# Row sums of the later score stages: mask planes as weights, one-hots streamed, results stored per block and turned at the stage's end

## The edit

In the first score stage nothing changes. In the later ones the operands of the row sums change places: the mask planes are the weights (4 columns) and the one-hots stream (128 columns). Product k writes the four PSUM partitions from k % 4 * 32 on, so that four partial sums stand in four quarters of the partitions. ScalarE copies the bank to SBUF and stores 64 KB per block; at the stage's end one transfer reads all blocks' sums back, VectorE adds the four quarters, TensorE turns the four planes and VectorE copies them to `rs`.

```diff
--- before.py
+++ after.py
@@ -222,6 +222,9 @@
         yv_at = OHW // 4
         yv = [extra[:, yv_at + k * 512:yv_at + (k + 1) * 512] for k in range(3)]
         assert yv_at + 3 * 512 <= TS
+        row_sums_sb = sb("row_sums_sb", [P, P])
+        gathered_sums = planes[0:NB, 0:4 * (NPL + 1) * P]
+        plane_sums = planes[0:NB, 4 * (NPL + 1) * P:5 * (NPL + 1) * P]
         plb = sb("plb", [P, NPL * C], BF16)
         xg = sb("xg", [P, XT * C])
         ixb = sb("ixb", [P, XT], I32)
@@ -287,6 +290,7 @@
         p_d = nc.dram_tensor("p_planes", [NB, P, NPL * C], BF16, kind="Internal").ap()
         q_d = nc.dram_tensor("q_table", [NP, C], F32, kind="Internal").ap()
         xd_d = nc.dram_tensor("xd_table", [NP, C], F32, kind="Internal").ap()
+        rs_d = nc.dram_tensor("row_sums", [NB, P, P], F32, kind="Internal").ap()
         srow_d = nc.dram_tensor("slow_rows", [SLOW, XP * S], F32, kind="Internal").ap()
         scol_d = nc.dram_tensor("slow_cols", [SLOW, XP * S], I32, kind="Internal").ap()
         sprow_d = nc.dram_tensor("slow_global_rows", [SLOW, XP * S], I32, kind="Internal").ap()
@@ -374,6 +378,11 @@
         high_ps = sem("high_plane_in_psum")
         low_ready = sem("low_plane_ready")
         total_added = sem("total_added")
+        rs_out = sem("row_sums_out")
+        rs_in = sem("row_sums_in")
+        rs_added = sem("row_sum_planes_added")
+        rs_turned = sem("row_sums_turned")
+        rs_ready = sem("row_sums_ready")
         scalar_copied = sem("planes_copied_by_scalar")
         vector_copied = sem("planes_copied_by_vector")
         last_ix = sem("last_indices")
@@ -695,6 +704,10 @@
                     first_one_hots()
                 else:
                     edge_loads(l)
+                if not first:
+                    wait_alone(sp, rs_out, value(sp, l * (NB * 16) + 16))
+                    sp.dma_start(gathered_sums.rearrange("r (g n) -> r g n", g=4),
+                                 rs_d.rearrange("r (g l) n -> r g (l n)", g=4)[:, :, 0:(NPL + 1) * P]).then_inc(rs_in, 16)
                 slow_loads(l, l * 2, True)
                 if first:
                     for kind in KINDS:
@@ -907,6 +920,7 @@
 
         @block.scalar
         def _(act):
+            act.sem_inc(rs_out, 16)
             for i in range(3):
                 act.sem_inc(or_out[i], 16)
             act.sem_inc(xT_ready, 2)
@@ -1018,6 +1032,13 @@
                         wait_alone(act, turn_one_hots, t * NT + j + 1)
                         nc.scalar.copy(orr[:, k * P:(k + n) * P], turn_to(j)[:, 0:n * P], saturate=False).then_inc(or_made, 1)
 
+                def row_sums(n, t, R):
+                    wait_alone(act, rs_ps, value(act, n + 2))
+                    wait_alone(act, rs_out, value(act, n * 16 - (NB * 16 - 16)))
+                    nc.scalar.copy(row_sums_sb[:], sum_bank[:, 0:P]).then_inc(or_done, 1)
+                    wait_alone(act, or_done, value(act, t + 2))
+                    act.dma_start(rs_d[bass.ds(R, 1), :, :].rearrange("o p n -> (o p) n"), row_sums_sb[:]).then_inc(rs_out, 16)
+
                 def row_planes(t, R):
                     wait_alone(act, z_ps, t * NG + NG)
                     nc.scalar.copy(plb[:], p_all[:, bass.ds(R * (NPL * C), NPL * C)]).then_inc(pl_ready, 1)
@@ -1027,6 +1048,7 @@
                     indices(t, R)
                     if late:
                         sigmoid(value(act, n - 1))
+                        row_sums(value(act, n - 1), value(act, t - 1), value(act, R - 1))
 
                 def first_block_of_rows(t, n, R, late):
                     if late:
@@ -1045,6 +1067,8 @@
                 sigmoid(value(act, layer * NB + NB - 1))
                 if first:
                     turned_one_hots(NB - 1, range(NT - 2, NT))
+                else:
+                    row_sums(value(act, layer * NB + NB - 1), value(act, layer * (2 * NB) + NB - 1), NB - 1)
 
             def scale_rows(t, R):
 
@@ -1296,9 +1320,21 @@
                         for i in range(3):
                             wait_alone(pe, or_in[i], (t - NB) * 16 + 16)
                     for k in range(TT):
-                        mm = pe.matmul(sum_bank[:, 0:NPL + 1], orr[:, k * P:(k + 1) * P], mk_upper[:, k, :],
-                                       start=(k == 0), stop=(k == TT - 1), skip_group_check=first)
+                        if first:
+                            mm = pe.matmul(sum_bank[:, 0:NPL + 1], orr[:, k * P:(k + 1) * P], mk_upper[:, k, :],
+                                           start=(k == 0), stop=(k == TT - 1), skip_group_check=True)
+                        else:
+                            at = k % 4 * (P // 4)
+                            mm = pe.matmul(sum_bank[at:at + NPL + 1, 0:P], mk_upper[:, k, :], orr[:, k * P:(k + 1) * P],
+                                           start=(k < 4), stop=(k >= TT - 4), skip_group_check=True)
                     mm.then_inc(rs_ps, 1)
+
+                def turn_sums():
+                    wait_alone(pe, rs_added, layer)
+                    for pl in range(NPL + 1):
+                        mm = pe.transpose(banks[1][:, pl * NB:(pl + 1) * NB], plane_sums[:, pl * P:(pl + 1) * P],
+                                          ident[0:NB, 0:NB])
+                    mm.then_inc(rs_turned, 1)
 
                 def table_part(g, late):
                     if not late:
@@ -1356,6 +1392,8 @@
                     for j in range(TURNS_LATE, NT):
                         turn(NB - 1, j)
                 row_sums(value(pe, layer * NB + NB - 1), value(pe, layer * (2 * NB) + NB - 1))
+                if not first:
+                    turn_sums()
 
             def slow_edges(layer):
                 def tile(q, at, b):
@@ -1970,6 +2008,15 @@
                     v.tensor_copy(rs[:, bass.ds(R, 1), :].rearrange("p o c -> p (o c)"), sum_bank[:, 0:NPL + 1]
                                   ).then_inc(or_done, 1)
 
+                def gathered():
+                    wait_alone(dve, rs_in, value(dve, layer * 16))
+                    v.tensor_reduce(plane_sums, gathered_sums.rearrange("r (g n) -> r n g", g=4), AX_X,
+                                    ALU.add).then_inc(rs_added, 1)
+                    wait_alone(dve, rs_turned, layer)
+                    v.tensor_copy(rs[:], banks[1][:, 0:(NPL + 1) * NB].rearrange("p (l r) -> p r l", l=NPL + 1)
+                                  ).then_inc(rs_ready, 1)
+                    wait_alone(dve, rs_ready, layer)
+
                 def hidden(t, n, g):
                     w = len(GROUPS[g]) * C
                     wait_alone(dve, lg_done, n * NG + SLOT_FREE[g])
@@ -2002,8 +2049,6 @@
                     if late:
                         masks(value(dve, n - 1), value(dve, R - 1))
                     for g in range(NG):
-                        if g == 3 and late:
-                            sums(value(dve, n - 1), value(dve, R - 1))
                         hidden(t, n, g)
                         if g:
                             logits(t, g - 1)
@@ -2056,7 +2101,10 @@
                     over_rows(dve, layer * (2 * NB), layer * NB, block_of_rows)
                 n = value(dve, layer * NB + NB - 1)
                 masks(n, NB - 1)
-                sums(n, NB - 1)
+                if first:
+                    sums(n, NB - 1)
+                else:
+                    gathered()
 
             def one_hots_of_slow_tile(sl):
                 for k in range(XS):
```

## The program it belongs to

```python
for l in range(N_LAYERS):
    f1 = jax.nn.relu(x[row] @ nb_W[l] + nb_b[l])
    f2 = jax.nn.relu(x[col] @ self_W[l] + self_b[l])
    h = jax.nn.relu(jnp.concatenate([f1, f2], axis=1) @ att1_W[l] + att1_b[l])
    log_alpha = (h @ att2_W[l] + att2_b[l])[:, 0]
    mask = jnp.clip(jax.nn.sigmoid(log_alpha) * (ZETA - GAMMA) + GAMMA, 0.0, 1.0)
    rowsum = jax.ops.segment_sum(mask, row, num_segments=n) + 1e-06
    d_inv_sqrt = jnp.clip(rowsum ** (-0.5), 0.0, 10.0)
    vals = mask * d_inv_sqrt[row] * d_inv_sqrt[col]
    x = jax.ops.segment_sum(vals[:, None] * x[col], row, num_segments=n)
    out = out + x
```

## The kernel as it stood

| | |
|---|---|
| time, median of 3 runs | 9127.14 us (9122.18 to 9129.28) |
| profiled execution | 9122.4 us, span 9120.6 us |
| PE busy | 7747.4 us (85%) |
| DVE busy | 7626.1 us (84%) |
| ACT busy | 3412.4 us (37%) |
| GB/s, slices 6 to 12 of 40 | 227 241 241 238 240 240 239 |
| one_hots<-extra, 224 KB, issue to landing | 4.0 us |
| extra<-one_hots, 352 KB, issue to landing | 2.6 us |

### Profiler output for the unedited kernel

How to read it: one execution, slowest core, us unless ns; L and a number is a source line. 1 busy time by engine, 2 the same in 40 slices (tenths; PEclk the granted TensorE clock), 3 DMA queues, 4 the chain that set the end, 5 groups by cost and what they waited for, 6 DMA issues and landing times. The chain is left out here.

```text
span 9120.6 us, 720461 instructions
## 1 busy us (share of the span) xinstructions
PE 7747.4 (85%) x287396; PEld 7408.1 (81%) x287396; DVE 7626.1 (84%) x13717; ACT 3412.4 (37%) x7099; POOL 2978.0 (33%) x3635
## 2 busy tenths in 40 slices
PE   0011589999998999999998999989999899969998
PEld 0011388888887999899998999979999899969997
DVE  9999689999998888788887888878888888886666
ACT  0010266666665444400000444430000244446664
POOL 0000400000003888510000788820000488852222
PEclk9855588998998999999999999999999899989997
DMA  1000267777775666577776666657777666656664
GB/s 30 0 0 9 71 227 241 241 238 240 240 239 177 178 179 178 147 209 219 219 219 202 172 178 178 178 156 219 219 221 219 173 178 178 178 136 195 195 196 117
DMA packets 981447, 1593.37 MB, mean 175 GB/s; under 512 B 248148, under 2 KB 729902, under 8 KB 980976
## 3 DMA queue, kind: packets, MB, share of 16 engines
q1 hardware_dynamic: 955338, 1563.58, 58.0%
q0 software_dynamic: 26016, 28.56, 1.8%
HBM read 1308.70 MB, written 283.01 MB: 175 GB/s over the span
## 5 line engine op out<-in xcount | busy, mean ns | idle before, releaser
L1251 PE MATMUL bank<-tab,extra 128*64 128x64 bf16 x172872 | 3036.0, 197 | 164.3 <-DVE tab L1702 62.8
L1251 PEld LDWEIGHTS bank<-tab,extra 128*64 128x64 fp8e4 x172872 | 2955.7, 113 | 242.9 <-issue 221.7
L824 POOL TENSOR_TENSOR planes<-planes 128x448 f32<-128x448 f32 (+1 forms) x2058 | 1946.1, 948 | 381.4 <-DVE planes L2110 331.6
L1064 ACT CAST bank<-planes 128x448 f32<-128x448 bf16 (+1 forms) x2058 | 1103.6, 545 | 1242.1 <-DVE planes L2103 1238.9
L1274 PE MATMUL bank<-plb,extra 128*128 128x64 bf16 x44100 | 1516.1, 195 | 10.1 <-ACT plb L1023 2.9
L1982 DVE SCALAR_TENSOR_TENSOR extra<-bank,a2w 128x448 f32<-128x448 f32 (+1 forms) x2058 | 1263.7, 629 | 280.6 <-PE bank L1274 241.3
L755 POOL DMA_INDIRECT xg<-q_table,ixb x294 | 277.3, 943 | 3631.1 <-DVE extra L1982 3594.5
L1274 PEld LDWEIGHTS bank<-plb,extra 128*128 128x128 fp8e4 x44100 | 1422.4, 100 | 27.4 <-issue 14.9
L2110 DVE TENSOR_TENSOR planes<-planes,bank 128x448 f32<-128x448 f32 (+1 forms) x2058 | 1281.9, 623 | 168.7 <-ACT bank L1064 99.6
L2103 DVE TENSOR_TENSOR planes<-bank,mask_all 128x448 f32<-128x448 f32 (+2 forms) x2058 | 1250.0, 619 | 185.7 <-PE bank L1251 113.4
L1378 PE MATMUL bank<-planes,extra 128*64 128x192 bf16 x29400 | 1382.4, 248 | 16.9 <-POOL planes L824 6.4
(11 more groups left out here) (272 smaller groups left out, 6978.2 us busy)
## 6 DMA issues: line engine op xcount, KB each, us to landing
extra<-one_hots SPq DMA_DIRECT2D x1372, 352.0 KB, 2.6
extra<-one_hots SPq DMA_DIRECT2D x2156, 224.0 KB, 4.1
extra<-one_hots SPq DMA_DIRECT2D x588, 208.0 KB
one_hots<-extra SPq DMA_DIRECT2D x490, 224.0 KB, 4.0
one_hots<-extra SPq DMA_DIRECT2D x294, 352.0 KB, 3.6
work<-slot_rows_cols SPq DMA_DIRECT2D x196, 352.0 KB, 5.0
work<-slot_rows_cols SPq DMA_DIRECT2D x294, 224.0 KB, 4.9
work<-slot_rows_cols SPq DMA_DIRECT2D x98, 208.0 KB, 5.0
```

Source lines behind the costliest of these rows:

```text
L824: nc.gpsimd.tensor_tensor(tiles(yrl[:, 2, a * C:b * C]), tiles(yrl[:, 1, a * C:b * C]), upper[:, 1, a:b, :], ALU.subtract).then_inc(low_re ...
L1064: nc.scalar.copy(tiles(z_banks[g][:, 0:(b - a) * C]), upper[:, 0, a:b, :]).then_inc(high_ps, 1)
L1251: mm = pe.matmul(bank[half * S:(half + 1) * S, i * C:(i + 1) * C], oct_[:, k * P + half * S:k * P + (half + 1) * S], tab[:, at:at + C], st ...
```

## Measured

Run time stayed within half a per cent, up by 0.18%.

The changed kernel took 9143.67 us (median of 39 runs, 9134.72 to 9156.97) against 9126.76 us for the kernel before in the same runs (39 runs, 9121.35 to 9139.37): ratio 1.0018, 95% interval 1.0013 to 1.0023. It is 17 us slower; 109 us less was forecast. The profiled execution has a span of 9142.4 us.

The account below looks back on a forecast made before the run. TensorE, busy 289 of 300 us, was taken to bound the later score stages. 9127 us less 131 (0.67 us in each of 196 blocks) plus 20 for both stage ends gave 9016; predicted 9018 us, range 8988 to 9070.

Parts of the forecast that it names:

- TensorE sets the pace: Later score stages: TensorE busy 289 of 300 us, so the row sums' 1.57 us a block is all on the path.
- four products overlap: Row sums: four products in a row, at partitions 0, 32, 64 and 96, overlap, 14 to 18 ns each.
- 0.9 us a block instead of 1.57, that saves 0.67 us: Row sums in the later score stages: 0.67 us less a block with the turnarounds, 131 us in 196 blocks.
- so the weight load sets that time: Products with 128 weight columns: 31 ns whether 64 or 4 columns stream, so loading weights sets their time.
- the ends of the stages cost 10 us each: End of each later score stage: store, read, reduction, four turns and a copy add 10 us, 20 us for both.
- VectorE can follow: Later score stages: VectorE waits 1.2 us a block for row products, so can follow a TensorE about 1 us faster.
- The way it was thought to end slower: Row sums: column quarters don't overlap, 50 products take 2.9 us, 1.3 us more a block, about 9400 us; chance slower 0.09.

## Review

### Why the prediction was wrong

**The main cause.** With GpSimd's gather of extra rows, once in each block, comes a pause of TensorE. It ends 1.3 us behind the gather's start, and in this kernel it falls into the row sums. Before the change they were slow enough to cover part of it; the faster ones only get to it sooner and wait. The profile of the changed kernel shows it: row-sum products were busy for 1.13 us a block instead of 1.55, but the gap after 32 of them grew from 0.35 to 0.7 us, and they held TensorE for 1.53 us instead of 1.57. What shows that it is the gather: moved two groups of row products later, with nothing else changed, it took the gap along, and the changed kernel took 9074.3 us against 9124.6 us for the kernel before on that chip. Let go earlier, among the lookups, it opened a gap there and the kernel took 9198.1 us. Nine kernels were traced, the one before and the changed one among them, in which the row sums, the gather and the code were moved about. Their later score stages hold 1,764 gathers, and behind 1,746 of these TensorE resumed 1.27 to 1.37 us after the gather's start. The same later gather in the kernel before the change gave 9119.7 us, no gain that can be told from nothing (0.9997, interval 0.9987 to 1.0007). So the exchange of the operands is worth 45 us, the ends of the stages paid, once the gather comes later in both kernels (55.5 us where the row sums were moved behind the pause in both, 9085.1 against 9140.7 us). Where the change put it, it is worth 9 us in the blocks, and the ends cost 26.

**That TensorE sets the pace: half right.** It was busy for 289 of 300 us. But "busy engine" was read as "each microsecond taken from it is a microsecond less". Between the start of the gather and the end of the pause it is not TensorE's work that counts. The gather is let go by the end of the first group of row products, so that group fixes when TensorE resumes, and whatever gets faster between the two is waited out. Only what stands behind the pause counted: 18 products and the turnaround, 0.39 us instead of 0.47.

**That four products overlap: right.** Products aimed at partitions 0, 32, 64 and 96 started in fours within 10 ns, one group every 55 ns, 14 ns a product. "14 to 18 ns" and "0.9 us a block with the turnarounds" had been forecast; out of the pause's reach the new row sums hold TensorE for 0.82 us. The Trainium skill, TensorEngine Tiling (Array Packing), section Theoretical Speedup, gives up to four times for at most 32 weight columns; the trace agrees, with four at a time.

**The step that failed: "0.9 us a block instead of 1.57, that saves 0.67 us".** The 1.57 us were treated as the cost of 50 products, all of it on the path. They were 50 products of 25 ns, 1.25 us, and a gap of about 0.33 us. The old form out of the pause's reach held TensorE for 1.25 us (4309.94 to 4311.19 with the row sums three groups later). So even unhindered the exchange saves 0.43 us a block on the row sums, not 0.67, and in place a block got 0.045 us shorter. Over 196 blocks the first difference is 47 us and the second 75; with 6 us more at the stage ends they make up the 128 us between the forecast's sum, 9016, and the 9143.67 measured.

The row on which the term stood said so: the 50 products came as 32 and 18 with 0.15 us of "issue" between them, in the middle of a run of equal products without a wait among them. In the first score stage the same 50 products stand in the trace as one run of 1.39 us (there the gather started only 1.0 us behind the first of them). That difference was not asked about. Busy time over count hid it as well: it gave 31 ns for a product with 4 streamed columns and for one with 64, "so the weight load sets that time". Single starts lie 25 and 29 ns apart. Busy time also counts the last product of every run to its end, 0.14 us more than the distance of the starts, and the gap made two runs of the row sums.

**That the ends of the stages cost 10 us each: right in kind, short in size.** They cost 12.9 and 13.4 us. The reduction of 2,048 elements took 3.62 us, not 2.9. The read of the sums came 5.8 us behind its issue, where 2.6 us had been taken from the loads of one-hots; the last store took less than was allowed, the read going out 1.65 us behind it and not 4.0. Not in the sum at all were the loads for the slow edges, which the read holds back: VectorE waited 2.25 us for what hangs on them, 1.4 us more than before.

**That VectorE can follow: right.** With blocks of 10.85 us (27,307 products in 600 us, with the gather later) VectorE still waited for row products, 43 us in 55 blocks.

**The way it was thought to end slower: wrong.** Column quarters that don't overlap would have given about 9400 us. They overlap; the loss came from a gap that no part of the forecast held.

**What stays open.** The runs show that the pause goes with the gather, but not by what means the gather holds up another engine. In the changed kernel TensorE's sequencer, which hands the engine its instructions, had passed the last wait ahead of the row sums at 4311.20; 33 weight loads had started by 4311.71, and the next started at 4312.41, with no wait between them. That the supply stops, and not the engine at its work, is a conclusion from the lengths of the gap. In all 96 blocks read the sequencer was 17 products ahead when it got to the waits for the row sums. If these 17 are still worked off when it stops, the pause is the gap and they together: by this estimate 0.84 us among row products (17 of 29 ns and 0.35), 0.77 us among the old row sums (17 of 25 ns and 0.34) and 0.92 us among the new ones (17 of 14 ns and 0.68). Among products of 43 ns the 17 last 0.73 us and hide nearly all of it, as in the segment stages. Among the lookups the same sum gives 1.2 us, which this doesn't explain.

Two ways are made unlikely by the traces. The gather's own transfer isn't what TensorE waits for: in all nine kernels its first DMA packet started 1.64 us or more behind the gather's start, when TensorE had resumed. Nor is a fetch of instructions over the DMA queues seen: while the blocks of these stages ran, the traces hold no instruction packet, but for one per stage in the kernel with shifted code. Where no gather is near, no gap is seen: at a stage's end the changed kernel's last 50 row sums run unbroken, while in the kernel before, with gathers for the slow edges running there, they came as 46 and 4. That gap ended 1.67 us behind a gather's start and not 1.3, with the clock granted at half; why, wasn't tested. The Trainium skill, DMA: Bandwidth & Descriptors, section SWDGE vs HWDGE vs iDMA, says that GpSimd computes the descriptors of its transfers in software and writes them to rings in SBUF; that a TensorE stream stands still meanwhile it doesn't say, and no run here shows that the writing is the cause. A gather issued in another way, or a kernel without one, wasn't tried.

### What to carry to other kernels

A run of equal instructions that the timeline splits, with idle time put down to "issue", holds a cost that doesn't belong to the instructions: take the distance of single starts (busy time over count was too long here, 31 ns for 25), compare with the same run elsewhere in the trace, and put only the difference that remains into the sum. Then look at what all the other engines start in the microsecond ahead of the gap, and whether its end keeps a fixed distance to one of them; here one moved wait settled it. Where a gather issued by GpSimd stops TensorE, put it where TensorE runs long products behind a full queue and away from short ones: under products of 43 ns it left no gap here, among row sums of 14 ns 0.7 us.

### What the runs showed of the hardware

- With a gather issued by GpSimd (0.95 us on the engine) TensorE's work pauses; it resumes 1.27 to 1.37 us behind the gather's start (1,746 of 1,764 gathers in nine kernels). What is seen of the pause depends on the products around it: gaps with medians of 0.29 to 0.35 us among products of 29 ns, 0.34 us among row sums of 25 ns, 0.7 us among row sums of 14 ns, 1.0 us in two parts among lookups of 16 ns, and none among products of 43 ns. By what means it comes is open.
- The sequencer runs 17 products ahead: in the block shown it reached the first wait ahead of the row sums at 4310.61, when the 49th of 66 row products started, and the count was the same in all 96 blocks of the stage that the trace has whole.
- With 4 weight columns at partitions 0, 32, 64 and 96 four products of 128 streamed columns run at once, 55 ns a group at the full clock (2.4 GHz), 107 ns at half of it at a stage's end, behind 6 us without products.
- From the last product in column quarters to the first over the full width TensorE took 0.15 us from start to start, where the old row sums gave way in 0.025 us. Into the row sums it was 0.16 us in both forms, so that isn't the price of the quarters.
